# Score products of two heads in the two 64-row halves of TensorE's array

**Trace summary.** The page is one execution under the profiler, slowest core; times in us unless marked ns, Lnnn a source line. Parts: engine busy times, 40 slices in busy tenths (PEclk is TensorE's granted clock), DMA queues, the critical chain, the costliest instruction groups (busy, mean ns, idle before and its releaser), DMA issues.

```text
span 1176.5 us, 22670 instructions
## 1 busy us (share of the span) xinstructions
PE 1105.9 (94%) x6752; PEld 450.2 (38%) x6752; DVE 830.1 (71%) x1624; ACT 697.2 (59%) x1368; POOL 176.8 (15%) x327
## 2 busy tenths in 40 slices
PE   6689999899999999997799999999999999899996
PEld 3232333333333334464233333333333334445544
DVE  7999888788878884337998888888888854400402
ACT  2155667677767778744356777677677778421320
POOL 7400002011100221312100020002011300100000
PEclk9699999999999999999999999999999999999998
DMA  5640000001010100005300010100001000000000
GB/s 190 222 174 15 29 22 15 19 27 35 2 33 13 34 2 2 2 1 188 102 1 28 16 35 7 36 21 15 15 28 34 1 2 1 1 0 1 19 0 18
DMA packets 37719, 41.33 MB, mean 35 GB/s; under 512 B 4208, under 2 KB 35952, under 8 KB 37488
## 3 DMA queue, kind: packets, MB, share of 16 engines
q1 hardware_dynamic: 36080, 32.79, 9.1%
q10 hardware_dynamic: 1536, 7.29, 1.7%
HBM read 26.03 MB, written 13.63 MB: 34 GB/s over the span
## 4 chain that ended last, share of the span: by engine, by line
PE 77%; DVE 15%; issue 3%; ACT 2%; DMA 1%; SPq 1%; POOL 0%; ACTq 0%; POOLq 0%; DVEq 0%
PE OT L642 21%; PE ST L624 18%; PE MX L596 17%; DVE maxp L1028 12%; PE ST L822 9%; PE MX L759 2%; PE MX L599 2%; ACT work L887 2%; PE ST L773 1%; PE MX L706 1%; PE ST L811 1%; PE MT L607 1%; DVE X L1072 1%; PE OT L751 1%; PE MT L727 1%
## 5 line engine op out<-in xcount | busy, mean ns | idle before, releaser
L1028 DVE TENSOR_REDUCE maxp<-MX 128x1 f32<-128x512 f32 (+3 forms) x1120 | 683.0, 668 | 102.8 <-PE MX L596 51.7
L887 ACT ACTIVATE work<-ST 128x512 f32<-128x512 f32 (+1 forms) x1152 | 580.9, 575 | 267.2 <-PE ST L624 263.1
L642 PE MATMUL OT<-work,Vq 128*32 128x512 f32 (+3 forms) x2560 | 294.7, 542 | 1.6 <-POOL work L464 1.6
L596 PE MATMUL MX<-Kn,Qn 128*128 128x512 bf16 (+3 forms) x768 | 252.0, 352 | 24.4 <-DVE maxp L1028 14.7
L624 PE MATMUL ST<-Qn,Kn 128*128 128x512 bf16 (+3 forms) x768 | 218.9, 341 | 9.8 <-issue 5.3
L596 PE MATMUL MX<-Kr,Qr 128*128 128x512 bf16 (+3 forms) x512 | 178.3, 363 | 4.0 <-DVE maxp L1028 3.7
L624 PE MATMUL ST<-Qr,Kr 128*128 128x512 bf16 (+3 forms) x512 | 156.4, 360 | 2.0 <-ACT work L887 0.5
L596 PEld LDWEIGHTS MX<-Kn,Qn 128*128 128x128 bf16 x768 | 74.7, 98 | 179.4 <-DVE maxp L1028 149.4
L822 PE MATMUL ST<-work,W 128*128 128x512 f32 x256 | 110.2, 592 | 0.0
L624 PEld LDWEIGHTS ST<-Qn,Kn 128*128 128x128 bf16 x768 | 70.7, 98 | 86.4 <-ACT work L887 40.5
L461 POOL TENSOR_TENSOR waited<-mhalf 128x4 f32<-128x4 f32 x96 | 19.0, 198 | 555.7 <-ACT work L887 555.7
(11 more groups left out here) (114 smaller groups left out, 623.3 us busy)
## 6 DMA issues: line engine op xcount, KB each, us to landing
Kr<-k_all SPq DMA_DIRECT2D x64, 96.0 KB, 2.3
Qn<-q_all SPq DMA_DIRECT2D x48, 96.0 KB, 2.3
Kn<-k_all SPq DMA_DIRECT2D x48, 96.0 KB, 2.3
W<-pack ACTq DMA_DIRECT2D x1, 3658.0 KB, 15.5
q_all<-O SPq DMA_DIRECT2D x8, 384.0 KB, 2.7
k_all<-O SPq DMA_DIRECT2D x8, 384.0 KB, 3.3
q_all<-O SPq DMA_DIRECT2D x8, 256.0 KB, 3.0
k_all<-O SPq DMA_DIRECT2D x8, 256.0 KB, 3.3
```

Of the source, the lines that this page charges most:

```text
L596: mm = pe.matmul(dst, Q[:, j // 2, at + i * P:at + (i + 1) * P], K[:, j // 2, j % 2, k * CH:k * CH + width], start=True, stop=k < c)
L642: mm = pe.matmul(OT[32 * j:32 * j + 32, t0:CH], Vq[:, tile, j, :], probs[:, u % SLOTS, j, col:col + CH - t0], start=(tile == 0), stop=(u i ...
L887: act.activation(probs[:, u % SLOTS, j, 0:WIDTH[u]], ST[:, (4 * u + j) % RING, 0:WIDTH[u]], ACT.Exp).then_inc(s_exp, 1)
L1028: dve.reduce_max(maxp[:, c % 2, 4 * i + j:4 * i + j + heads, k], MX[:, b % RING, 0:heads * width].rearrange("p (h n) -> p h n", h=heads), ...
```

**Old kernel.**

| what | value |
|---|---|
| time, median of 3 runs | 1177.54 us (1177.13 to 1178.63) |
| span of the profiled execution | 1176.5 us |
| TensorE matmul (PE) busy | 1105.9 us, 94% |
| VectorE (DVE) busy | 830.1 us, 71% |
| ScalarE (ACT) busy | 697.2 us, 59% |
| GpSimd (POOL) busy | 176.8 us, 15% |
| chain that ended last | PE 77%, DVE 15%, issue 3%, ACT 2% |

**Reference program.**

```python
scores = einsum('bhtd,bhsd->bhts', q, k) / sqrt(8)
scores = where(causal, scores, -inf)
probs = softmax(scores, axis=-1)
attn = einsum('bhts,bhsd->bhtd', probs, v)
```

**Change tried.** The key tensors lose the copy for the second head. A score product takes only the rows of its own head (48, or 51 with the maximum), so that the products of heads 2a and 2a+1 lie in the two 64-row halves of the array; each has a bank of its own. The maxima are made by pairs of heads into two of four MX banks (two slots in place of three), and one reduction reads both banks. The mask is added by two products of 64 rows for each head, with mask and identity also stored with swapped halves. A step has two calls of `scores` (a pair each) in place of four, on the same three ST banks. The rows of maxima take a turn in the ST ring, whose uses are now numbered in one sequence. The loops over quads are unrolled, and the constants of the start are set in other places.

```diff
-            def max_block(L, g, b):
+            def max_pair(L, g, b):
...
-                if not (L == 0 and isinstance(g, int) and g == 0 and b < RING):
-                    pe.wait_ge(s_red, n - 2 if b >= RING - 1 else n - 1)
-                for h in range(heads):
-                    j = j0 + h
-                    dst = MX[:, b % RING, h * width:(h + 1) * width]
-                    mm = pe.matmul(dst, Q[:, j // 2, at + i * P:at + (i + 1) * P],
-                                   K[:, j // 2, j % 2, k * CH:k * CH + width], start=True, stop=k < c)
+                if n >= 2:
+                    pe.wait_ge(s_red, n - 1)
+                for x in range(heads):
+                    dst = [MX[:, 2 * (n % 2) + h, x * width:(x + 1) * width] for h in range(2)]
+                    for h in range(2):
+                        rows = slice(ROWS * h, ROWS * h + MROW)
+                        mm = pe.matmul(dst[h], Q[rows, a0 + x, at + i * P:at + (i + 1) * P],
+                                       K[rows, a0 + x, k * CH:k * CH + width], start=True, stop=k < c)
                     if k == c:
-                        mm = pe.matmul(dst[:, i * P:(i + 1) * P], ident16[:, :], mask_ts[:, :], start=False, stop=True)
+                        for part, sel in enumerate((ident16, ident_sw)):
+                            for h in range(2):
+                                rows = slice(ROWS * h, ROWS * (h + 1))
+                                mm = pe.matmul(dst[h][:, i * P:(i + 1) * P], sel[rows, :], mask16[rows, part, :],
+                                               start=False, stop=part == 1)
                 mm.then_inc(s_max, 1)
...
-            def scores(L, g, u, j):
+            def scores(L, g, u, a):
...
-                    pe.wait_ge(s_exp, idx - 2)
-                bank = ST[:, (4 * u + j) % RING, :]
+                n = use(L, g, u, 2 * a)
+                if n + 1 >= RING:
+                    pe.wait_ge(s_exp, n + 1 - RING + 1)
                 for tile, t0, col in tiles:
-                    mm = pe.matmul(bank[:, col:col + CH - t0], K[:, j // 2, j % 2, tile * P:(tile + 1) * P],
-                                   Q[:, j // 2, at + t0:at + CH], start=True, stop=True)
-                mm.then_inc(s_st, 1)
+                    for h in range(2):
+                        rows = slice(ROWS * h, ROWS * h + MROW + 3)
+                        mm = pe.matmul(ST[:, (n + h) % RING, col:col + CH - t0], K[rows, a, tile * P:(tile + 1) * P],
+                                       Q[rows, a, at + t0:at + CH], start=True, stop=True)
+                        if tile == tiles[-1][0]:
+                            mm.then_inc(s_st, 1)
...
                 scores(L, g, u, 0)
-                max_blocks(0)
-                scores(L, g, u, 1)
-                max_blocks(1)
+                max_pairs(0)
+                if rows_of(g, u):
+                    max_rows(L, *rows_of(g, u))
                 if u >= LAG:
-                    sums(L, g, u - LAG, new)
-                elif not new:
+                    sums(L, g, u - LAG, g == 0)
+                elif g:
                     sums(L, g - 1, NSTEP + u - LAG, False)
-                max_blocks(2)
...
-                scores(L, g, u, 2)
-                max_blocks(3)
+                max_pairs(1)
                 if not more and u >= OUT_STEP:
                     out_stages(L, u - OUT_STEP, EARLY)
-                scores(L, g, u, 3)
+                scores(L, g, u, 1)
...
-                    _, i, j, heads, k, width = BLOCKS[b]
-                    dve.wait_ge(s_max, NMAX * G + b + 1)
-                    dve.reduce_max(maxp[:, c % 2, 4 * i + j:4 * i + j + heads, k],
-                                   MX[:, b % RING, 0:heads * width].rearrange("p (h n) -> p h n", h=heads), AX_X)\
-                       .then_inc(s_red, 1)
+                    _, i, a0, heads, k, width = PAIRS[b]
+                    n = NMAX * G + b
+                    dve.wait_ge(s_max, n + 1)
+                    dve.reduce_max(maxp[:, c % 2, 4 * i:4 * i + 4, k].rearrange("p (a h) -> p h a", h=2)
+                                   [:, :, a0:a0 + heads],
+                                   MX[:, 2 * (n % 2):2 * (n % 2) + 2, 0:heads * width]
+                                   .rearrange("p h (a n) -> p h a n", a=heads), AX_X).then_inc(s_red, 1)
```

More of the change, by code:

```diff
@@ L87, with pairs_of @@
 RING = 3
[L91 to L98, removed]
+def pairs_of(c):
+    full = [(i, a, 1, k, CH) for k in range(c) for i in range(TPC) for a in range(2)]
+    return full + [(0, 0, 2, c, P), (1, 0, 2, c, 2 * P)] + [(i, a, 1, c, (i + 1) * P) for i in (2, 3) for a in range(2)]
+PAIRS = [(c, *pair) for c in range(NC) for pair in pairs_of(c)]
+NMAX = len(PAIRS)
+MAX_END = [max(b for b in range(NMAX) if PAIRS[b][0] == c) + 1 for c in range(NC)]
 TURN = STEP0[3] - 3
 def blocks_done():
-    cost = [n * width + P // 2 for _, _, _, n, _, width in BLOCKS]
+    cost = [2 * n * width + P for _, _, _, n, _, width in PAIRS]
     share = [sum(cost[:n]) / sum(cost) for n in range(NMAX + 1)]
@@ L136, with rows_of, bank_uses, use @@
 EARLY = TPC * (NC - 1)
+def rows_of(g, u):
+    new = g == 0 and u < CUT
+    ahead, c = (START_ROWS_AT if new else ROWS_AT).get(u, (QUADS, 0))
+    return (g + ahead, c) if g + ahead < QUADS else None
+def bank_uses():
+    at = {(0, 0): 0}
+    for g in range(QUADS):
+        for u in range(NSTEP):
+            for j in range(4):
+                if j == 2 and rows_of(g, u):
+                    at[rows_of(g, u)] = len(at)
+                at[g, u, j] = len(at)
+    return at
+USE = bank_uses()
+NUSE = len(USE)
+def use(L, *what):
+    return NUSE * L + USE[what]
 MLP1 = [("gate", 0), ("gate", 1), ("turn", 3), ("h1", 0), ("h1", 1), ("h2", 0), ("h2", 1), ("out", 0), ("gate", 2),
@@ L167, in program @@
         R = sb("R", [P, len(ROWV), D])
+        swapped = sb("swapped", [P, 2, P])
         X = sb("X", [P, NT, D])
@@ L171, in program @@
         ident16 = sb("ident16", [P, P], BF16)
-        mask_ts = sb("mask_ts", [P, P], BF16)
+        mask16 = sb("mask16", [P, 2, P], BF16)
+        ident_sw = sb("ident_sw", [P, P], BF16)
         Qn = sb("Qn", [P, 2, 3 * CH], BF16)
-        Kn = sb("Kn", [P, 2, 2, 3 * CH], BF16)
+        Kn = sb("Kn", [P, 2, 3 * CH], BF16)
         Qr = sb("Qr", [P, 2, CH], BF16)
-        Kr = sb("Kr", [P, 2, 2, T], BF16)
+        Kr = sb("Kr", [P, 2, T], BF16)
         V = sb("V", [P, NT, H, HD])
@@ L210, in program @@
         ST = psum("ST", [P, RING, 512])
-        MX = psum("MX", [P, RING, 512])
+        MX = psum("MX", [P, 4, 512])
         OT = psum("OT", [P, 512])
-        MT = psum("MT", [P, 512])
-        bank_of = [ST[:, 0, :], ST[:, 1, :], ST[:, 2, :], MX[:, 0, :], MX[:, 1, :], MX[:, 2, :], OT[:, :], MT[:, :]]
+        MT = MX[:, 3, :]
+        bank_of = [ST[:, 0, :], ST[:, 1, :], ST[:, 2, :], MX[:, 0, :], MX[:, 1, :], MX[:, 2, :], OT[:, :], MT]
         half = [ST[:, 0, :], ST[:, 1, :], ST[:, 2, :], MX[:, 2, :]]
@@ L225, in v_bank @@
         def v_bank(L, c):
-            return MT[:, :] if L else bank_of[(5 * c + 4) % 8]
+            return half[0] if L else bank_of[(5 * c + 4) % 8]
         def w(name, k=0, n=None):
@@ L243, in program @@
         s_ang = [sem("s_ang0"), sem("s_ang1")]
-        s_cst = sem("s_cst")
+        s_half = sem("s_half")
+        s_vz = sem("s_vz")
+        s_vones = sem("s_vones")
+        s_knones = sem("s_knones")
+        s_krones = sem("s_krones")
         s_c16 = sem("s_c16")
@@ L387, in _ @@
                 if L == 0:
-                    sp.wait_ge(s_cst, 11)
+                    sp.wait_ge(s_krones, 1)
                 for k in range(NC - 1):
@@ L395, in _ @@
                 place_max(L, 0, 2)
-                with sp.Fori(0, QUADS - 1) as g:
+                for g in range(QUADS - 1):
                     back(L, g, True)
@@ L408, in _ @@
         def _(pool):
[L410 to L426, removed]
+            pool.memset(mhalf[:, :], -0.5).then_inc(s_half, 1)
+            pool.memset(Vq[:, :, :, :], 0.0).then_inc(s_vz, 1)
+            pool.wait_ge(s_vz, 1)
+            pool.memset(Vq[:, :, :, HD:HD + 1], 1.0).then_inc(s_vones, 1)
+            pool.wait_ge(s_half, 1)
             def add_bias(phase, name, c):
@@ L451, in take_values @@
                 pool.tensor_copy(Vq[:, TPC * k:TPC * (k + 1), :, 0:HD],
-                                 V[:, TPC * k:TPC * (k + 1), bass.ds(4 * g, 4), :]).then_inc(s_vq, 1)
+                                 V[:, TPC * k:TPC * (k + 1), 4 * g:4 * g + 4, :]).then_inc(s_vq, 1)
             def clear_early(L, g, u):
                 G = QUADS * L + g
-                if not (L == 0 and isinstance(g, int) and g == 0 and u == DIAG[0]):
+                if G or u != DIAG[0]:
                     pool.wait_ge(s_tri, len(DIAG) * G + DIAG.index(u))
-                pool.wait_ge(s_exp, 4 * (NSTEP * G + u + 1))
+                pool.wait_ge(s_exp, use(L, g, u, 3) + 1)
```

(131 more changed lines are left out.)

30 lines of the change are left out of this document (9 added, 21 removed).

**Estimate beforehand.** TensorE, waiting in order for the first exponential, was to bound full steps at 2.9 us against 2.83. Full steps +17, masks +5, last head groups +12, layer starts -10, loops -5: together +19, so 1196 us, range 1135 to 1248.

**Effect.** Slower: a run takes 5.0% more time than it did.

The kernel became slower: 1236.79 us (median of 4 runs, 1235.07 to 1237.68) against 1178.07 us (four runs of the kernel before); the ratio is 1.050 (95% interval 1.0485 to 1.0514). The profiled execution spans 1235.9 us against 1176.5.

The account below looks back on a forecast made before the run.

Parts of the forecast that it names:

- the largest term, +17 us for the full steps: Steps with scores and maxima together: 2.9 us each against 2.83, over some 238 steps, +17 us.
- the 15 us of savings: Layer starts where only VectorE bounds, -10 us, and unrolled loops, -5 us (guess).
- The halves run together: Score and maximum products: eight of 0.22 us become four pairs, 0.88 us a step in place of 1.77.
- The new wait eats what is saved: Between back-to-back score pairs on three banks: about 1.07 us waiting for the first exponential, 2.9 us a step against 2.83.
- The last quad: Last group of heads, without maxima: gains a 0.85 us wait, loses 0.44; +0.4 x 15 steps x 2 layers = +12.
- Starts, loops and masks: Layer starts bound by VectorE -10 us, unrolled loops -5 (guess), masks with twice as many half-row products +5.
- The way to the other side: Full steps: exponential wait hidden, VectorE's 2.4 to 2.5 us bounds; saves about 75 us, 1100 us; chance of faster 0.31.

**Why the forecast had the direction and missed the size.**

The main cause of the measured outcome is the order of issue. The change puts the second score pair of a step and the first of the next back to back on three banks, and TensorE, in order, waits for ScalarE's first exponential, 0.69 us idle in each full step. So a full step takes 2.83 us as before, although TensorE has 151.5 us less to do in all. With the pairs set apart, by moving the sums between them and nothing else, the kernel took 1165.8 to 1168.4 us in place of 1236.8, about 1% below the 1178 before the change. The loss itself, 58.7 us where 19 were forecast, has two main parts: 30.5 us that came back with a higher clock when the wait was filled with a product that nothing needs (1206.3 us), and the last quads of the layers (the last four heads, where no maxima of a next quad are left to make), which then were still 20.9 us longer than before.

The steps of the forecast that failed are in its sum: it put TensorE's clock at nothing, and the last quads at half of what they cost. The direction was right partly by luck: the largest term, +17 us for the full steps, came out as 0, and the 15 us of savings against it were not seen.

- **The halves run together: right.** A pair took 0.39 us from start to end, as one product did. The Trainium skill says the same on "TensorE: Matmul & The Clock Gate", in Part 3 on packing: products in different row groups start about 4 ns apart. The trace agrees: the two products of a score pair start 3 or 4 ns apart in 567 of 640 pairs.
- **The new wait eats what is saved: right.** Forecast were 1.07 us from the second pair of a step to the first of the next and 2.9 us a step; measured were 1.06 and 2.83, the same as before. The difference is in the sums: they were counted with the 1.06 us from their start to their end, but the next pair starts 1.00 us after them. The 0.1 us added for the later half to end is there (0.31 us from the last pair to the sums, 0.23 from pair to pair). So the term of +17 us for 238 steps was 0: 15 steps of the last chunk of a quad took 44.3 us before and 44.1 after. The Trainium skill names the pattern on "TensorEngine Tiling (Array Packing)", in "PSUM Bottleneck": tiling speeds up TensorE but not the evacuation of its banks. The trace agrees, with ScalarE's exponential at 599 ns before and 595 after.
- **The last quad: mis-sized by half.** The forecast added 0.4 us to each of 15 steps, 12 us for both layers; measured were 2.73 to 3.31 us a step, +0.58, and 24.4 us for both. The scores cost what was forecast (1.39 us a step with the wait, against 0.96). But the output products that stand in these steps took 0.92 us in place of 0.77, which the forecast had at nothing, and the loss began ahead of the 15 steps: the stretch before them went from 30.7 to 36.5 us, their own from 36.8 to 43.1. With the clock mostly restored 20.9 of the 24.4 were left.
- **The clock: the step that was missing.** The sum had no term for it; it priced each wait as if TensorE came back at full speed. Measured: a granted clock of 0.923 in the mean against 0.984, and in one stretch of the same instructions 36.0 us at 0.98 against 42.9 at 0.78. Filling the waits for ScalarE gave 30.5 us back, about half of the loss. The Trainium skill describes short idle gaps between groups of products that let the clock fall and rise again on "TensorE: Matmul & The Clock Gate", in the section on psum-queue depth-cycling. This trace agrees in part: the clock was at its half level (1.2 in place of 2.4 GHz) in 22 stretches, against 6 before, but five of the six stretches of 15 full steps, with a gap of 0.69 us in each step, ran at 1.00 throughout.
- **Starts, loops and masks: -15 us hoped for, +5 feared, neither seen by itself.** The time to the first evacuation of the sums rose from 76.1 to 78.7 us, and was 78.9 when the wait was filled, with TensorE's clock still at its half level from 33 to 71 us; what holds the start was not tried. What the unrolled loops gave and what the half-row masks cost wasn't measured.
- **A wait that no term had.** The product that turns the maxima into rows now stands ahead of the sums of its step, and TensorE waits there for VectorE, 21.4 us in all in place of 3.5. What it costs the kernel was not tried by itself.
- **The way to the other side.** 1100 us were named if the wait were hidden and VectorE set the step at 2.4 to 2.5 us. With the pairs apart the full step was 2.39 us, but by another way: the 1.07 us from pair to pair stayed and were filled, and a step in which VectorE idled for 0.62 us was no shorter. The kernel took 1166 to 1168 us; the clock stayed at 0.92, and TensorE still waited 85.3 us in all for VectorE's reductions.

What stays open is how the fall of the clock divides between the waits for ScalarE and those for VectorE: it rose to 0.96 when the first were filled and to 0.97 when the reductions were cut short. It also stays open why the same instructions kept the full clock in one layer and lost it in the other.

**What to carry to other kernels.**

When one instruction becomes two that need two banks at once, count again, for each place in the in-order queue, which bank the next pair waits for and what other work stands in between; here the same work in another order was worth 68 us. Put the long work that depends on neither (here the sums) between two users of a short ring. And when TensorE gets less to do without the end coming nearer, its idle time may not be free, as here: look at the granted clock of the same stretch before and after.

**What the runs showed of the hardware.**

- The same stretch of instructions ran at two mean clocks in one execution: 0.98 in layer 0 (TensorE busy 26.20 of 36.04 us) and 0.78 in layer 1 (32.87 of 42.93 us), where it spent the last part at the half level.
- An additional fp32 product of 288 columns per step, put where TensorE waited, made the kernel 30.5 us faster, and the mean clock rose from 0.923 to 0.963.
- One reduction over two banks (128 x 1024) took 1222 ns, against 684 for one bank: 146 ns less than two.
